# First two experts of both stages in plain fp32, relu kept in PSUM in the first stage, low halves of the weights on GpSimd

**Profile.** How to read it: one execution, slowest core, us unless ns; L and a number is a source line. 1 busy time by engine, 2 the same in 40 slices (tenths; PEclk the granted TensorE clock), 3 DMA queues, 4 the chain that set the end, 5 groups by cost and what they waited for, 6 DMA issues and landing times. The chain is left out here.

```text
span 90.7 us, 1695 instructions; the slowest of 8 cores (88.7 to 90.7 us)
## 1 busy us (share of the span) xinstructions
PE 78.5 (87%) x579; PEld 73.3 (81%) x579; DVE 70.7 (78%) x161; ACT 49.5 (55%) x124; POOL 39.8 (44%) x43
## 2 busy tenths in 40 slices
PE   4999385579969949989988996999999999999980
PEld 4998274479959839979867995889999999999960
DVE  1433689999999999999997795574499999993950
ACT  2221294706975855987940421462497749799200
POOL 1060379899977690044686613000000001776440
PEclk9999999995899999999999999999999999999999
DMA  1989999970000960000000000000000194000001
GB/s 26 253 163 219 323 345 284 336 281 23 0 0 4 217 246 0 4 0 7 0 0 0 0 0 0 0 7 0 0 0 3 21 282 172 0 0 0 0 4 58
DMA packets 2632, 7.42 MB, mean 82 GB/s; under 512 B 432, under 2 KB 832, under 8 KB 2624
## 3 DMA queue, kind: packets, MB, share of 16 engines
q1 hardware_dynamic: 2336, 7.23, 27.2%
q10 hardware_dynamic: 288, 0.09, 0.4%
HBM read 7.18 MB, written 0.15 MB: 81 GB/s over the span
## 5 line engine op out<-in xcount | busy, mean ns | idle before, releaser
L483 ACT ACTIVATE hF<-up_ps,pcol 128x256 f32<-128x256 f32 x64 | 26.3, 476 | 12.4 <-PE up_ps L293 12.4
L819 POOL TENSOR_TENSOR facc<-facc,gated 128x256 f32<-128x256 f32 x12 | 12.8, 1064 | 30.9 <-DVE gated L694 30.1
L660 DVE TENSOR_TENSOR hlo<-hF,hhi 128x512 fp32r<-128x512 f32 x30 | 23.9, 797 | 1.6
L346 PE MATMUL down_ps<-hlo,w2hi 128*128 128x256 f32 x64 | 18.9, 296 | 2.9 <-DVE hlo L660 2.4
L287 PE MATMUL up_ps<-zhi,w1lo 128*128 128x256 f32 x64 | 18.7, 294 | 1.5 <-DVE zhi L630 1.5
L340 PE MATMUL down_ps<-hhi,w2lo 128*128 128x256 f32 x64 | 18.3, 287 | 0.4 <-DVE gated L694 0.3
L293 PE MATMUL up_ps<-zlo,w1hi 128*128 128x256 f32 x64 | 18.5, 295 | 0.0
L288 PE MATMUL up_ps<-zhi,w1hi 128*128 128x256 f32 x64 | 18.5, 290 | 0.0
L341 PE MATMUL down_ps<-hhi,w2hi 128*128 128x256 f32 x64 | 17.8, 280 | 0.0
L346 PEld LDWEIGHTS down_ps<-hlo,w2hi 128*128 128x128 f32 x64 | 12.0, 188 | 4.7 <-DVE hlo L660 3.8
L225 PE MATMUL up_ps<-zeros 128*128 128x256 f32 x73 | 14.1, 337 | 1.2 <-DVE zeros L750 1.2
(11 more groups left out here) (128 smaller groups left out, 103.1 us busy)
## 6 DMA issues: line engine op xcount, KB each, us to landing
wraw<-experts SPq DMA_DIRECT2D x8, 512.0 KB, 11.5
gbc<-gate_rows SPq DMA_DIRECT2D x4, 512.0 KB, 5.4
shp<-decay_shapes SPq DMA_DIRECT2D x1, 384.0 KB, 13.9
wattn<-attn_weights SPq DMA_DIRECT2D x1, 260.0 KB, 3.5
xs<-x_rows SPq DMA_DIRECT2D x1, 128.0 KB, 2.8
out_rows<-xs SPq DMA_DIRECT2D x1, 128.0 KB, 1.7
ident_t<-identity ACTq DMA_DIRECT2D x1, 64.0 KB, 3.0
gate_rows<-gT SPq DMA_DIRECT2D x2, 8.0 KB
```

Source lines behind the costliest of these rows:

```text
L346: return pe.matmul(dst, w2hi[:, e, tile(d)], hlo[:, G % NH, i * SEQ:(i + 1) * SEQ], start=False, stop=(d == DQ - 1))
L483: act.activation(hF[:, G % NH, i * SEQ:(i + 1) * SEQ], up_ps[G % NU][:, i * SEQ:(i + 1) * SEQ], ACT.Relu, bias=pcol[:, COL_B1 + n:COL_B1 + ...
L660: dve.tensor_tensor(hlo[:, G % NH, :], hF[:, G % NH, :], hhi[:, G % NH, :].bitcast(F32), ALU.subtract).then_inc(lo_done, 1)
L819: pool.tensor_tensor(facc[:, :], facc[:, :], gated[:, e % 2, :], ALU.add).then_inc(sum_done, 1)
```

**Old kernel.**

| of the profiled core | us |
|---|---|
| busy: TensorE, VectorE, ScalarE, GpSimd | 78.5, 70.7, 49.5, 39.8 |
| first attention: first transpose of u (L233) to first `up` matmul (L287) | 7.31 to 18.63 |
| second attention: the same | 56.26 to 63.15 |
| first stage: first `up` matmul to the end of its last `down` | 18.63 to 49.67 |
| second stage: the same | 63.15 to 86.94 |
| TensorE's granted clock, 18 to 22, 22 to 27, 27 us to the end | 0.77, 0.84, 1.00 |

**Task.**

```python
def ffn(x):
    q, k, v = x @ Wq + bq, x @ Wk + bk, x @ Wv + bv
    attn = softmax(q @ k.T / sqrt(128))
    x = x + (attn @ v) @ Wo + bo
    gates = softmax(x @ Wg + bg)                       # 8 experts, all used
    hmid = relu(einsum('bsh,ehd->bsed', x, W1) + b1)
    eout = einsum('bsed,edh->bseh', hmid, W2) + b2
    return x + einsum('bse,bseh->bsh', gates, eout)

x = x + 0.5 * ffn(layernorm(x))
x = x + retrieval(layernorm(x))                        # causal scores with decay
x = x + 0.5 * ffn(layernorm(x))
```

**Modification.** The pairs of the first two experts (p = 0 to 3) are multiplied in plain fp32, from the weights as loaded, in `up` and `down` of both stages; so is `down` of the last pair (p = 15). Their weights and hidden values are not split. The casts of the other experts' weights all lie on ScalarE, beginning after the attention, and the low halves all on GpSimd. In stage 0 the relu of a pair that is split is written back into its PSUM bank, from which the high and low halves are then made; in stage 1 it goes to SBUF as before. Eight of the eleven split pairs of each stage are cast on ScalarE, three on VectorE; VectorE now also adds the gated results. Three groups of `fill` matmuls are left out, and the load of the eighth expert and of the decay shapes is issued after the gates of stage 0.

```diff
-FILL = {"xT": 6, "u": 4, "uT": 14, "q": 2, "probs": 8, "context": 2, "up": 4, "retrieval": 2}
+FILL = {"xT": 0, "uT": 14, "q": 2, "probs": 8, "context": 2, "up": 4, "retrieval": 2}
-GATES_T_AT = 5
-GATES_EVAC_AT = 4
-GATE_AT = (9, 10, 11, 12, 13, 14)
-HI_ON_ACT = (9, 10, 12, 13, 14)
+GATES_T_AT = (3, 3)
+GATES_EVAC_AT = (2, 2)
+GATE_AT = (8, 9, 10, 11, 12, 14)
+WHOLE, IN_BANK, IN_SBUF = range(3)
+WHOLE_UP = 4
+MODE = ((WHOLE,) * WHOLE_UP + (IN_BANK,) * (NPAIR - 1 - WHOLE_UP) + (WHOLE,),
+        (WHOLE,) * WHOLE_UP + (IN_SBUF,) * (NPAIR - 1 - WHOLE_UP) + (WHOLE,))
+HI_ON_DVE = ((4, 5, 6), (4, 7, 10))
+SPLITS = [(k, p) for k in range(PHASES) for p in range(NPAIR) if MODE[k][p] != WHOLE]
+HIS_ACT = [(k, p) for k, p in SPLITS if p not in HI_ON_DVE[k]]
+HIS_DVE = [(k, p) for k, p in SPLITS if p in HI_ON_DVE[k]]
+W_HALF = PAIR * P
+CASTS_FIRST = ((2, 0), (2, 1))
+CASTS_AT = {0: ((3, 0),), 1: ((3, 1),), 2: ((4, 0), (4, 1)), 3: ((5, 0),), 4: ((5, 1),),
+            5: ((6, 0),), 6: ((6, 1),), 9: ((7, 0),), 10: ((7, 1),)}
+WHOLE_EXPERTS = WHOLE_UP // PPE
+LOADS_FIRST = 7
+DPOW_AT = 11
...
+        gated = [b[:, SEQ:2 * SEQ] for b in down_ps]
...
+        def bank_free(k, p):
+            G = NPAIR * k + p - NU
+            if G < 0:
+                return None
+            before = G // NPAIR, G % NPAIR
+            return lo_of(*before) if MODE[before[0]][before[1]] == IN_BANK else (relu_done, PAIR * (G + 1))
...
@@ SyncE: after the gates of stage 0 @@
+                if k == 0:
+                    for e in range(LOADS_FIRST, NE):
+                        sp.dma_start(wraw[:, e, :, :], experts[:, e, :, :]).then_inc(w_in[e], 16)
+                    sp.dma_start(shp[:, :, :, :], decay_shapes).then_inc(shapes_in, 16)
...
@@ TensorE @@
-                fill(FILL["up"])
+            def up_whole(k, p):
+                e = p // PPE
+                if p % PPE == 0:
+                    pe.wait_ge(w_in[e], 16)
+                free = bank_free(k, p)
+                if free:
+                    pe.wait_ge(*free)
+                for tokens in (tile(0), tile(1)) if p == 0 else (slice(0, SEQ),):
+                    if p == 0:
+                        pe.wait_ge(z_done, TL * k + 1 + tokens.start // P)
+                    for i in range(PAIR):
+                        d = (p % PPE) * PAIR + i
+                        dst = pair_bank(k, p)[:, i * SEQ + tokens.start:i * SEQ + tokens.stop]
+                        last = pe.matmul(dst, wraw[:, e, 0, tile(d)], zF[:, tokens], start=True, stop=True)
+                last.then_inc(up_ready, 1)
...
             def up(k, p):
+                if p < WHOLE_UP:
+                    up_whole(k, p)
+                    return
+                if p == WHOLE_UP:
+                    pe.wait_ge(zlo_done, k + 1)
                 for i in range(PAIR):
-                    if p >= PPE or i > 0:
-                        up_high(k, p, i)
+                    up_high(k, p, i)
                     up_low(k, p, i)
...
             def down(k, p):
...
-                        pe.wait_ge(gate_done, (NE - 1) * k + e - 3)
+                        pe.wait_ge(sum_done, (NE - 2) * k + e - 3)
...
+                if MODE[k][p] == WHOLE:
+                    pe.wait_ge(relu_done, PAIR * (NPAIR * k + p + 1))
+                    for i in range(PAIR):
+                        d = (p % PPE) * PAIR + i
+                        last = pe.matmul(dst, wraw[:, e, 1, tile(d)], kept(k, p)[:, i * SEQ:(i + 1) * SEQ],
+                                         start=(d == 0), stop=(d == DQ - 1))
...
-            fill(FILL["u"])
             for k in range(PHASES):
                 attention(k)
-                pe.wait_ge(zhi_done, TL * (k + 1))
-                for p in range(PPE):
-                    up_high(k, p, 0)
-                logits(k)
-                pe.wait_ge(zlo_done, k + 1)
                 for p in range(NPAIR + LAG):
                     if p < NPAIR:
                         up(k, p)
+                    if p == 0:
+                        logits(k)
...
@@ ScalarE @@
+            def cast_w_hi(e, n):
                 act.wait_ge(w_in[e], 16)
+                cols = slice(0, W_HALF if (e, n) == (NE - 1, 1) else HID)
+                act.copy(whi[:, e, n, cols], wraw[:, e, n, cols]).then_inc((w1hi_done, w2hi_done)[n][e], 1)
...
             def attention(k):
...
                 if k == 0:
-                    split_w_hi(1)
...
             def relu(k, p):
...
+                    h = up if MODE[k][p] == IN_BANK else kept(k, p)[:, cols]
+                    act.activation(h, up, ACT.Relu, bias=pcol[:, COL_B1 + n:COL_B1 + n + 1]).then_inc(relu_done, 1)
 
             def hi(k, p):
+                act.wait_ge(relu_done, PAIR * (NPAIR * k + p + 1))
+                if slot_free(k, p):
+                    act.wait_ge(*slot_free(k, p))
+                h = pair_bank(k, p)[:, :] if MODE[k][p] == IN_BANK else kept(k, p)
+                act.copy(hhi[:, slot(k, p), :], h).then_inc(hi_act_done, 1)
-            def end_hi(k):
...
                 if k == 0:
-                    split_w2_hi(3)
-                    split_w_hi(4)
+                    for e, n in CASTS_FIRST:
+                        cast_w_hi(e, n)
                 for p in range(NPAIR):
                     relu(k, p)
                     if p == 0:
                         gate_exp(k)
+                    if (k, p) in HIS_ACT:
+                        hi(k, p)
...
                     if k == 0:
+                        for e, n in CASTS_AT.get(p, ()):
+                            cast_w_hi(e, n)
...
@@ VectorE @@
             def attention(k):
...
-                    split_w1_hi(0)
...
-                    split_w2_hi(0)
...
-                    split_w1_hi(2)
-                    split_w2_hi(2)
-                    split_w1_hi(3)
...
+                    dve.tensor_tensor(zF[:, tile(i)], context_ps[i], ub[:, tile(i)], ALU.add).then_inc(z_done, 1)
+
+            def split_z(k):
                 dve.wait_ge(z_done, TL * (k + 1))
+                dve.tensor_copy(zhi[:, :], zF[:, :]).then_inc(zhi_done, 1)
+                dve.wait_ge(zhi_done, k + 1)
+                dve.tensor_tensor(zlo[:, :], zF[:, :], zhi[:, :].bitcast(F32), ALU.subtract).then_inc(zlo_done, 1)
+
+            def residual():
+                dve.wait_ge(x2T_done, 1)
+                dve.tensor_tensor(facc[:, :], zF[:, :], x2T[:, :], ALU.add).then_inc(facc_set, 1)
...
-            def end_lo(k, i):
...
             def gate(k, e):
...
+            def add(k, e):
+                dve.wait_ge(gate_done, (NE - 1) * k + e + 1)
+                if k == 0 and e == 0:
+                    dve.wait_ge(facc_set, 1)
+                if e >= 1:
+                    dve.wait_ge(sum_done, (NE - 2) * k + e)
+                if e < NE - 2:
+                    so_far = zF if k and e == 0 else facc
+                    dve.tensor_tensor(facc[:, :], gated[e % 4], so_far[:, :], ALU.add).then_inc(sum_done, 1)
+                else:
+                    for t in (1, 0):
+                        dve.tensor_tensor(facc[:, tile(t)], gated[e % 4][:, tile(t)], facc[:, tile(t)], ALU.add
+                                          ).then_inc(end_sum_done, 1)
...
                 gate_shift(k)
+                split_z(k)
+                if k == 0:
+                    residual()
                 for p in range(NPAIR):
...
                     if p == 0:
                         gate_sum(k)
+                    if (k, p) in HIS_DVE:
+                        hi(k, p)
+                    if (k, p) in SPLITS:
+                        lo(k, p)
                     for e in range(NE - 2):
                         if p == GATE_AT[e]:
                             gate(k, e)
+                            add(k, e)
...
@@ GpSimd @@
             def split_w_lo(e):
+                for n in range(2):
+                    cols = slice(0, W_HALF if (e, n) == (NE - 1, 1) else HID)
+                    pool.wait_ge((w1hi_done, w2hi_done)[n][e], 1)
+                    pool.tensor_tensor(wlo[:, e, n, cols], wraw[:, e, n, cols], whi[:, e, n, cols].bitcast(F32), ALU.subtract
+                                       ).then_inc((w1lo_done, w2lo_done)[n][e], 1)
-            def add(k, e):
...
+            for e in range(WHOLE_EXPERTS, NE):
                 split_w_lo(e)
```

More of the change, by code:

```diff
@@ L42 @@
 NR = len(RETRIEVED)
[L45 to L48 removed]
+GATES_T_AT = (3, 3)
+GATES_EVAC_AT = (2, 2)
+GATE_AT = (8, 9, 10, 11, 12, 14)
 GATE_HALVES = 2
[L52 to L55 removed]
+WHOLE, IN_BANK, IN_SBUF = range(3)
[6 more added lines that the diff above has]
+HIS_DVE = [(k, p) for k, p in SPLITS if p in HI_ON_DVE[k]]
+KEPT = [(k, p) for k in range(PHASES) for p in range(NPAIR) if MODE[k][p] != IN_BANK]
+NF = 6
+W_HALF = PAIR * P
[5 more added lines that the diff above has]
+DPOW_AT = 11
 def macaron(nc, x, experts, attn_weights, params, identity, decay_shapes, out, gate_rows):
@@ L154, in macaron @@
         zeros_set, mhalf_set = sem("zeros_set"), sem("mhalf_set")
```

(120 more changed lines are left out.)

127 lines of the change are left out of this document (29 added, 98 removed).

**Effect.** Run time went down by 7.9%.

The kernel with the change takes 84.99 us (median of four runs, 84.64 to 85.18), against 92.22 us before; the ratio is 0.921 with a 95% interval of 0.916 to 0.926, so it is 7.2 us faster. Medians are of all executions of a kernel; ratios and their intervals leave out those in which one die (cores 0 to 3 or 4 to 7) ran longer at a lower granted clock. The profiled execution took 85.04 us, with a span of 83.2 us on its slowest core, 7.5 us less than before.

What follows compares the result with a forecast made beforehand. The prediction took VectorE to bound the first expert stage, ScalarE after the change, and TensorE the second. Its sum was 92.0 - 6 + 1 - 0.3 = 86.7 us; it predicted 86.8 us, range 84.9 to 89.6.

Steps and rivals of the forecast that it cites:

- the largest term: First attention and first expert stage: the stage's end comes 6 us sooner, near 43.5 us.
- one step: First expert stage: ScalarE becomes the bound in VectorE's place, with 27 us of work.
- VectorE bounds the first stage and TensorE the second: Expert stages before the change: VectorE busy 4.93 of 5.00 us in the first, TensorE 5.00 of 5.00 in the second.
- The first attention shrinks by about 3 us: First attention, 11.3 us against 6.9 in the second: removing VectorE's weight casts between its steps saves about 3 us.
- Up begins at 15.5 us: Start of the first expert stage: with the shorter attention, its up matmuls begin near 15.5 us.
- ScalarE becomes the bound, and the stage ends at 43.5 us: First expert stage: ScalarE's relus, casts and small pieces take 27 us and set its end near 43.5 us, 6 us sooner.
- Plain fp32 costs 1.6 us a stage and the second stage loses 1 us: Both expert stages: eighteen blocks at 0.44 against 0.35 us cost 1.6 us each; second stage gets 0.6 back at its end.
- The strongest way to a slower kernel: First stage: ScalarE feeds TensorE no faster than VectorE did and missing warm-up matmuls lower the clock: 93.0 us; slower 0.08.

**Why the forecast held, and where it was off.**

The forecast was a gain of 5.2 us (from 92.0 to 86.8 us, range 84.9 to 89.6; its terms add up to 86.7); it was 7.2 us (84.99 against 92.22). The direction and most of the mechanism were right, the largest term was too small, and one step was wrong. That the time still fell inside the range, 0.1 us above its lower end, is in part luck: `up` began 3.3 us sooner than forecast, and 1.35 us of that went again in a first stage that was longer than forecast for a reason that the forecast did not have.

**Main cause.** On the slowest core the first expert stage ends 8.0 us sooner (its fold begins at 41.55 instead of 49.59 us), and the rest of the program moves up with it. Two parts of the change are both needed. The first takes the weight casts out of VectorE's queue in the first attention, which falls from 11.32 to 6.53 us: with five casts and four GpSimd low halves put back there, and all else as changed, the attention took 11.95 us and the kernel 89.4 us, 3.2 us less than the kernel before instead of 7.2. (TensorE's clock was lower in it, 0.81 from 35 to 45 us, so not all of the difference is the casts and halves.) The second lets the stage bear the earlier start. In the kernel before, with the casts moved behind the attention and nothing else changed, `up` began 3.4 us sooner and the first stage grew by 4.3 us, and the kernel took 93.7 us, 1.1% longer than before, because TensorE then waited 5.3 instead of 2.4 us for VectorE's subtractions. The plain fp32 of the first two experts does part of that: with all experts split and z split first, the two faster of four executions took 87.5 and 88.25 us, some 3 more than with it. What VectorE's fewer casts of hidden pairs, the adds that moved to it and the later load are worth, no run shows alone.

**VectorE bounds the first stage and TensorE the second.** Right. VectorE's busy time between 22 and 27 us fell from 4.93 to 3.88 of 5.00 us, and TensorE's rose from 4.36 to 5.00. Before the change the first stage took 30.9 to 31.0 us on all eight cores, at a mean TensorE clock of 0.94 as at 1.00: TensorE's speed did not matter there.

**The first attention shrinks by about 3 us.** Right in cause, too small in size: 4.79. The two attentions differ by 4.5 us in the kernel before, and the forecast took about 3 of it. What was not read is that the first cast waited 1.58 us for the load of an expert, with the key bias behind it, and that beside GpSimd's subtractions a cast took 1.50 instead of 0.43 us. The Trainium skill, "SBUF — State Buffer", section "Who interferes with whom", says that VectorE's copies and casts in a two-port mode contend with GpSimd for a port pair that the two share, that its operations with two SBUF inputs contend with a GpSimd instruction that reads SBUF, and that the one that comes second is blocked for the other's whole instruction. The trace agrees: 0.43 against 1.50 us for the cast, 0.42 against 1.38 for a subtraction of 128x256. The same section of the Trainium skill says that an operation with at most one SBUF input, outside the two-port modes, does not contend; the trace agrees, as cast and subtraction from PSUM took 0.69 us each beside GpSimd.

**Up begins at 15.5 us.** It began at 12.20: 1.8 us more from the attention, and 1.64 us that stood in no term, since the transposes of u now come that much sooner (5.67 against 7.31 us), most of it for the missing fill matmuls. That term was put at nothing, and the earlier start did buy nothing. With the fills put back `up` began 2.0 us later and the kernel took 84.8 us, the same within the intervals, as no core then waited more than 0.4 us for the gates; the kernel before without its fills took 92.6 us, the same as with them.

**ScalarE becomes the bound, and the stage ends at 43.5 us.** Wrong, although the length came out near: 29.35 us on the slowest core against 28.0 forecast, which is luck. The sum of ScalarE's work was about right (26.0 us in the stage against 27), but its queue began at 12.8 us, and from 22 us on TensorE was busy without a gap: TensorE bounds this stage now. On six of the eight cores, where it ran at full clock and waited 0.4 to 1.0 us for the gates, the stage took 25.9 to 26.9 us, close to the 24.8 of the second. On the two slowest it took 29.2 and 29.4 us, not because of ScalarE but because TensorE waited 2.6 and 2.7 us for the gates and then ran at a clock of 0.66 and 0.67 from 20 to 25 us. The gates came late since VectorE's split of z and its residual sum, at 1.38 and 1.48 us, met GpSimd's low halves: on these two cores GpSimd made four in a row, while on the other six it paused for 0.9 us after two, and the two VectorE operations took 0.42 us each. The forecast asked whether those halves would be ready in time, not whom they would hold up.

**Plain fp32 costs 1.6 us a stage and the second stage loses 1 us.** Right: 0.43 us a block of 256 columns against 0.35 for three passes, and the second stage is 1.02 us longer. The Trainium skill, "FP8 and Floating Point Precision", section "TensorE Precision Notes", says that true fp32 takes four passes; 0.43 us is 3.7 times the 0.117 us of one fp32r matmul, which is close to that.

**The strongest way to a slower kernel** was that ScalarE would hold TensorE up and the missing fills would lower the clock. ScalarE did not. The clock did fall on the slowest core, as it does in the kernel before (0.67 and 0.66 from 20 to 25 us); in the kernel before this cost the stage nothing, as its 30.9 us at full clock show, and after the change an estimated 1.6 us (about 3.5 us of matmuls at 0.21 instead of 0.117 us).

**Left open.** Keeping the relu in PSUM is worth about 1% (86.0 us with it in SBUF): with it in SBUF TensorE waits 0.3 to 0.6 us for low halves of hidden pairs on six cores and 0.55 us longer for the gates on the slowest, and no run shows what the rest is. How much of the some 3 us of plain fp32 is the wait that it fills and how much the clock, no run separates. The second attention is 0.40 us shorter; 0.33 of it is the missing fill matmuls, as it takes 6.73 instead of 6.40 us with them put back. Why GpSimd's pause ahead of the gates is missing on two cores alone is not shown.

**What to carry to other kernels.**

Before work is moved out of one stage, look at which engine bounds the stage that it, or the work behind it, moves into: the same move made this kernel 1.1% slower alone, and with the next stage relieved it was worth up to 4 us. Look at all cores and not only at the slowest: here six of the eight had already got rid of a wait that still set the time on two. Read the one instruction that has two durations in a trace (0.43 and 1.50 us) and find what ran beside it; then let the slowed engine take an operand from PSUM while the other works, which was worth about 1% here. An independent piece of work that needs no preparation, even at 0.43 us a block instead of 0.35, is well placed where everything else still waits for its halves.

**What the runs showed of the hardware that was not expected.**

VectorE's slowing beside GpSimd follows the operands, not the size: a product of two SBUF operands of one element a partition took 1.23 us where it met a low half (before, 19.52 us) and 0.15 us where it did not (after, 12.43 us), while 128x512 from PSUM stayed at 0.69 us.

In the kernel with the casts put back and in the two with all experts split, the granted clock was 0.81 from 35 to 45 us with TensorE busy throughout; fp32r matmuls then came every 0.133 instead of 0.117 us. It struck the four cores of one die together, while the other die was back at 1.00 by 40 us; with the fills put back, one die was at 0.85 to 0.94 from 25 to 35 us and the other at 1.00. In the kernel before with only the casts moved, two cores of a die were at 0.89 to 0.91 from 75 to 85 us and its other two at 1.00. In the kernels before and after it was 1.00 on all cores in those stretches, and through the second stage too, with TensorE busy throughout. No run isolates why. The Trainium skill, "TensorE: Matmul & The Clock Gate", section "Part 1: The HAM clock gate", names a limiter that takes a die to 13/16 of its clock, and 0.81 is that value.
